# Layer 0 of a two-layer gated cross-attention kernel: top-12 threshold applied by GpSimd ahead of the exponential, scores and context prepared earlier

### What is the reference?

```python
x = x + tanh(g_xattn[0]) * L0_xattn(layernorm(x), ctx_1024, ctx_1024, ...)
x = x + tanh(g_ffn[0]) * L0_ffn(layernorm(x), w1, b1, w2, b2)   # 8 experts, one for each sample; 512 -> 2048 -> 512, gelu
...                                                              # layer 1
# L0_xattn: 16 heads of 32 columns
rel = einsum('bhqd,bhkd->bhqk', q, k) * scale                    # 512 queries x 120 keys
top_rel = top_k(rel, 12)[0]
threshold = top_rel[..., -1:]
attn = where(rel < threshold, -inf, rel)
attn = softmax(attn, axis=-1)
out = einsum('bhqk,bhkd->bhqd', attn, v)
return out @ Wo.T + bo
```

### What does the change do?

- Step `i`'s threshold is applied ahead of exp, by GpSimd (`cut`): four TENSOR_SCALARs write a penalty into `ex`, (score < 12th largest) x LOWEST, and one TENSOR_TENSOR adds the scores. ACT's exp then reads and writes `ex` and sums the rows itself (`accum_out`). DVE's mask (L719) and `p_done` are gone; those who waited for it wait for `e_done` or `cut_done`.
- `LAG` is 3: the scores run at `r = i - 2` (`k` = 13 on), the search at `r = i - 1` (`TOPK_AT`), the cut at `r = i`, exp at `r = i + 1`, transposes and value products at `r = i + 2` and `i + 3` as before. Five `sc`, `top1`, `top2` instead of three.
- Two value banks, `bV` = `bO` and `bT1`, in turn by tile. The second transposes move from `r` = 12 to `r` = 14 of a tile's count and use `bT0`; their halves go to `r` = 15.
- The context of the next sample is prepared in the turn before, at `r` = 18 (transposes, in `bP`), 20 (K) and 23 (V, in `bP`); the first one ahead of turn 0. `ao` gets its own tile, and the load of the next `cx` is issued at the turn's head behind that of `x`.
- The last five down quarters stand at `r` = 15, 18, 22, 24, 25. A turn has 43 stations. Two `hp` (hidden values before their split) instead of three.
- The loop has six turns; the seventh full turn stands behind it, without a next context.

```diff
-LAG = 1
+AO_T, WO_AT, RES_AT, NORM_AT, XT_AT, XLOW_AT = 8, 9, 10, 11, 14, 15
+CX_AT, K_AT, V_AT = 18, 20, 23
+LAG = 3
 FIRST = NM - LAG
+TOPK_AT = FIRST + 1
 REAR = NM - 1
-STATIONS = REAR + STEPS + 10
-DOWN_AT = [REAR + n for n in (1, 2, 3, 4, 5, 6, 8, 10, 11, 12, 14, 15, 16, 18, 19, 20)]
+STATIONS = REAR + STEPS + XLOW_AT - 3
+DOWN_AT = [REAR + n for n in (1, 2, 3, 4, 6, 7, 8, 10, 11, 12, 14, 15, 18, 22, 24, 25)]
-NSC = 3
+NSC = 5
...
+        ao = sb("ao", [P, D])
-        ao = cx
-        hp = [sb(f"hp{i}", [P, S]) for i in range(3)]
+        hp = [sb(f"hp{i}", [P, S]) for i in range(2)]
+        bV = [bO, bT[1]]
...
-            turn(0, None)
-            with eng.Fori(0, B - 1) as c:
-                turn(c + 1, c)
-            turn(None, B - 1)
+            turn(0, None, 1)
+            with eng.Fori(0, B - 2) as c:
+                turn(c + 1, c, c + 2)
+            turn(B - 1, B - 2, None)
+            turn(None, B - 1, None)
...
+                if nxt is not None:
+                    hold(cxt_ps, b, 1)
+                    sp.dma_start(cx[0:KEYS, :], io["ctx_1024"][nxt]).then_inc(ld_c, 16)
...
+                def cut(i):
+                    wait(pool, top_done, b, i + 1)
+                    if i >= 2:
+                        wait(pool, pt_ps, b, i - 1)
+                    pool.nop(nofuse=True)
+                    for j in range(HG):
+                        ins = nc.gpsimd.tensor_scalar(ex[i % 2][:, j, :], sc[i % NSC][:, j, :],
+                                                      top2[i % NSC][:, j, TOP - 9:TOP - 8], LOWEST, ALU.is_lt, ALU.mult)
+                    ins.then_inc(pen_done.sem, 1)
+                    wait(pool, pen_done, b, i + 1)
+                    nc.gpsimd.tensor_tensor(ex[i % 2][:], ex[i % 2][:], sc[i % NSC][:], ALU.add).then_inc(cut_done.sem, 1)
...
-                    for n in range(2 * NT):
-                        power(n)
+                    for k in range(STATIONS):
+                        r = k - REAR
+                        if k < NT:
+                            power(k)
+                        if 0 <= r < STEPS:
+                            cut(r)
+                        if (r - RES_AT) % 4 == 0 and 0 <= (r - RES_AT) // 4 < NT:
+                            power(NT + (r - RES_AT) // 4)
...
-                            wait(act, p_done, b, s - NSC + 1)
+                            wait(act, cut_done, b, s - NSC + 1)
                         nc.scalar.activation(sc[s % NSC][:], four(bS[:, 0:HG * KEYS]), ACT.Copy).then_inc(s_copy.sem, 1)
...
                         wait(act, nb_done, b, i + 1)
+                        wait(act, cut_done, b, i + 1)
                         for j in range(HG):
-                            ins = nc.scalar.activation(ex[i % 2][:, j, :], sc[i % NSC][:, j, :], ACT.Exp,
-                                                       bias=nb[:, i % 2, j:j + 1], scale=EXP0)
+                            h = i % NG * HG + j
+                            ins = nc.scalar.activation(ex[i % 2][:, j, :], ex[i % 2][:, j, :], ACT.Exp,
+                                                       bias=nb[:, i % 2, j:j + 1], scale=EXP0,
+                                                       accum_out=rsum[:, i // NG, h:h + 1])
                         ins.then_inc(e_done.sem, 1)
...
-                        wait(pe, p_done, b, i + 1)
+                        wait(pe, e_done, b, i + 1)
...
-                        if g == 0 and t:
-                            wait(pe, o_norm, b, t)
+                        if g == 0 and t >= 2:
+                            wait(pe, o_norm, b, t - 1)
...
-                            hold(p_done, s - NSC + 1)
+                            hold(cut_done, s - NSC + 1)
+                            hold(nb_done, s - NSC + 1)
...
-                            ins = vec.scalar_tensor_tensor(ex[i % 2][:, j, :], sc[i % NSC][:, j, :],
-                                                           top2[i % NSC][:, j, TOP - 9:TOP - 8], ex[i % 2][:, j, :],
-                                                           ALU.is_ge, ALU.mult, accum_out=rsum[:, t, h:h + 1])
-                        ins.then_inc(p_done.sem, 1)
```

More of the change, by code:

```diff
@@ L413, in mlp @@
                         nc.scalar.activation(w2x[0][:, i, :], w2r[i % 2][:], ACT.Copy, scale=WS).then_inc(w2_hi.sem, 1)
+                if c is None:
+                    for n in (CX_AT, K_AT, V_AT):
+                        context(b, n)
                 for k in range(STATIONS):
@@ L422, in turn @@
                         attention(k)
+                    if nxt is not None:
+                        context(nxt, k - REAR)
                     if c is not None and k >= NM:
@@ L487, in attention @@
                         ins.then_inc(k_ps.sem, 1)
[L488 removed]
+                    if n == V_AT:
                         for k in range(NK):
[L490 to L491 removed]
+                            product(bP[0:KEYS, :], lambda h: cxt[h][:, k, :], lambda h: wv[h][:, k, :], k, NK + 1)
+                        mm(bP[0:KEYS, :], lower[:, 0:KEYS], bow[:], start=False, stop=True).then_inc(v_ps.sem, 1)
+                def attention(k_):
+                    s, r = k_ - FIRST, k_ - REAR
                     if 2 <= k_ < 2 + NT:
@@ L608, in _, with turn @@
             dve.wait_ge(s_setup, 1)
-            def turn(b, c):
+            def turn(b, c, nxt):
                 chain.n = 0
```

167 lines of the change are left out of this document (84 added, 83 removed).

### What does the profiler show before the change?

How to read it: one execution, slowest core, us unless ns; L and a number is a source line. 1 busy time by engine, 2 the same in 40 slices (tenths; PEclk the granted TensorE clock), 3 DMA queues, 4 the chain that set the end, 5 groups by cost and what they waited for, 6 DMA issues and landing times. The chain is left out here.

```text
span 3311.4 us, 47624 instructions
## 1 busy us (share of the span) xinstructions
PE 2711.2 (82%) x15456; PEld 1505.6 (45%) x15456; DVE 1962.9 (59%) x5750; ACT 1333.0 (40%) x2643; POOL 380.7 (11%) x468
## 2 busy tenths in 40 slices
PE   3788888888888788889348888988879898887988
PEld 2544444453544444454125445463544546444463
DVE  4768575766857576674246555474655647465472
ACT  3454353635435363644253333333323334332332
POOL 1000000000000000000003021130312213031120
PEclk8698898989898898989659999999999999989999
DMA  2030211203031130303410000000000000000000
GB/s 73 1 118 14 92 53 58 87 10 122 14 100 45 59 86 32 104 10 121 151 55 1 16 14 17 13 1 17 13 17 13 17 1 13 17 13 17 13 1 13
DMA packets 66959, 135.03 MB, mean 41 GB/s; under 512 B 8137, under 2 KB 9161, under 8 KB 64688
## 3 DMA queue, kind: packets, MB, share of 16 engines
q1 hardware_dynamic: 62032, 123.23, 11.7%
q10 hardware_dynamic: 4224, 8.39, 0.7%
q0 software_dynamic: 480, 0.34, 0.1%
HBM read 106.77 MB, written 16.78 MB: 37 GB/s over the span
## 5 line engine op out<-in xcount | busy, mean ns | idle before, releaser
L441 PE MATMUL bM<-w2xl,hxh 128*128 128x512 f16 x512 | 217.1, 424 | 0.0
L440 PE MATMUL bM<-w2xh,hxh 128*128 128x512 f16 x512 | 216.8, 423 | 0.0
L442 PE MATMUL bM<-w2xh,hxl 128*128 128x512 f16 x512 | 215.5, 421 | 0.0
L299 POOL TENSOR_TENSOR rstd<-vare,half 128x1 f32<-128x1 f32 x64 | 42.5, 664 | 1454.7 <-DVE vare L627 1454.7
L369 ACT ACTIVATE sc<-bS 128x480 f32<-128x480 f32 x128 | 73.0, 570 | 299.1 <-PE bS L442 294.8
L521 PE MATMUL bO<-v,pt 120*128 120x32 f32 x1024 | 148.1, 292 | 47.8 <-DVE cx L691 47.8
L1271 ACT ACTIVATE l_qkth<-l_bT 128x512 f16<-128x512 f32 x128 | 76.5, 598 | 274.9 <-PE l_bT L1466 274.9
L521 PEld LDWEIGHTS bO<-v,pt 120*128 120x128 f32 x1024 | 147.2, 221 | 54.4 <-ACT pt L387 22.2
L702 DVE MAX8 top<-sc 128x8 f32<-128x120 f32 x512 | 107.2, 274 | 101.0 <-ACT sc L369 100.7
L1194 POOL TENSOR_TENSOR l_ex<-l_sc,l_smax 128x480 f32<-128x480 f32 x128 | 126.4, 987 | 334.4 <-DVE l_smax L1736 333.5
L379 ACT ACTIVATE ex<-sc,nb 128x120 f32<-128x120 f32 x512 | 160.4, 384 | 4.0
(11 more groups left out here) (412 smaller groups left out, 7643.9 us busy)
## 6 DMA issues: line engine op xcount, KB each, us to landing
w1r<-w SPq DMA_DIRECT2D x128, 256.0 KB, 2.7
w2r<-w SPq DMA_DIRECT2D x128, 256.0 KB, 2.6
xin<-x SPq DMA_DIRECT2D x8, 1024.0 KB, 5.8
xb<-xr SPq DMA_DIRECT2D x8, 1024.0 KB, 4.7
mid<-xb ACTq DMA_DIRECT2D x8, 1024.0 KB, 4.9
l_xin<-mid SPq DMA_DIRECT2D x8, 1024.0 KB, 6.0
out<-l_xo SPq DMA_DIRECT2D x8, 1024.0 KB, 4.2
l_xo<-L_ffn_w_fc SPq DMA_DIRECT2D x2, 1024.0 KB, 6.5
```

Of the source, the lines that this page charges most:

```text
L440: mm(out, lhs(0), rhs(0), start=(k == 0), stop=False)
L441: mm(out, lhs(0), rhs(1), start=False, stop=False)
L442: return mm(out, lhs(1), rhs(0), start=False, stop=(k == n - 1))
```

### How long did it take before?

| | us |
|---|---|
| median of three runs | 3313.79 (3300.41 to 3314.52) |
| the profiled execution | 3313.26 |
| its span | 3311.4 |
| PE busy | 2711.2 (82%) |
| DVE busy | 1962.9 (59%) |
| ACT busy | 1333.0 (40%) |
| POOL busy | 380.7 (11%) |

### What did the forecast say?

The vector engine's 5.4 us station was taken to hold up TensorE's 4.45; seven full turns (5 x 165 + 158.5 + 154.2) save 194 us and turn 0 saves 6, so 3313.3 - 200 = 3113 us, range 3072 to 3210.

### Did it help?

The edit saved 5.2% of the run time.

The changed kernel takes 3139.23 us (median of four runs, 3128.73 to 3147.49), the kernel before 3314.15 in the same comparison: ratio 0.9479, 95% interval 0.9433 to 0.9524. The forecast was 3113, its range 3072 to 3210 holds the result, and the direction is right.

A forecast was written before the change was run, and what follows sets the result against it.

The forecast's parts named there:

- The 165 us of a turn: Full layer-0 turn: front 58.6, rear 92.6, branch 8.7, left-over waits 5; 191.2 us before.
- the front's 58.6: Front of a full turn: 64.4 us less 5.8 for the context work moved to the rear.
- The branch's 8.7 us: Turn's end: TensorE's gap at the loop's branch, kept at 8.7 us in the sum.
- The other waits were 5: Full turn: 1.5 us as the pipe fills, 1 at each of two stations without down quarter, 1.5 in the tail.
- Rival (d): More than forecast: branch gap shrinks, 3 us x 5, turn 0 gains 11 more: 3070 and below; chance 0.05.
- the vector engine's station of 5.4 us is what TensorE waits for: Rear of a turn: the vector engine's station is 5.4 us, TensorE's own 4.45, so TensorE waits.
- the 31 us: Rear and end of a full turn: time per turn with TensorE idle or at its lower clock.
- GpSimd's cut: Rear stations: four TENSOR_SCALARs and one add take 2.8 us, 2.1 to 4.1, under TensorE's 4.45.
- Exp with row sums: ScalarE in the rear: row sums add 0.4 us per station, 0 to 0.9; 3.4 of 4.45 us, hidden.
- The shared ports: First five steps: cuts up to 0.42 us longer each for vector splits; 3113 if hidden, 3128 in the open.
- Rival (b): Rear: GpSimd and search exclude each other, 6 to 7.3 us a station, 3410 us; chance 0.06.
- Rival (a): Rear: the chain through ScalarE sets a station of 5.2 us, 3197 us, 3155 to 3250; chance 0.22.

The follow-up runs named there:

- The run with 5.46: Changed kernel with two more TENSOR_SCALARs and one more wait in each of GpSimd's cuts: 3312.12 us.
- the last try: Changed kernel with a lead of four and the next MLP's second weight tile split at the turn's end: 3123.21 us, ratio 0.942 to the kernel before.

### Why was the prediction right, and where it was not?

**The number.** Layer 0 was forecast to end 200 us earlier and ends 196.2 earlier: turn 0 by 8.0 (forecast 6), the seven full turns by 185.3 (194), the last MLP and what joins it by 2.9 (0). The profiled execution took 3128.73 us, 15.7 above the forecast: 3.8 of layer 0, and 11.7 of layer 1, which the sum left alone and which is longer by TensorE's busy time in unchanged code. The median, 3139.23, is another 10.5 above; no profile shows that execution, but the mean granted clock of the four runs goes with their times (0.929 and 0.928 in the two shorter ones, 0.924 and 0.923 in the longer).

**The 165 us of a turn** came out at 164.7 in the turn read here (163.0 to 169.0 in the loop), from errors that cancel. The bottom of the sum, 151.2 us, was taken for TensorE's work, but the front's 58.6 in it is a length and holds 2.9 of idle time (64.4 less 61.5), so the work in it is 148.3. TensorE is busy for 152.8: 4.5 more (151.3 in the two turns with a granted clock of 0.98). The branch's 8.7 us were kept, and 2.1 are there: 6.6 less. The other waits were 5 and these 2.9, and are 9.8 (11.9 idle in all): 1.9 more. That these come to nearly nothing is luck. Rival (d) had named the smaller gap at the branch, x landed before it, and the runs give that a part of the gap (2 to 2.7 us in the kernel before); its own terms, 3 us x 5 and 11, come to 3087 and not to 3070.

The largest of the waits is the fill of the pipe, 3.7 where 1.5 was allowed. The first cut took 4.77 us (894.52 to 899.29) and the first exp stands behind it, with a load of exp's table that the prediction did not have:

```profile
899.37 1.28 ACT L413 ACT_TABLE_LOAD   x1 [3.03 <-POOL ex L323]
```

In the kernel before the same load ran while the vector engine still searched (at 1012.05), since exp read the raw scores. Behind the cut it is 1.28 us of the chain.

**The step that failed** is "the vector engine's station of 5.4 us is what TensorE waits for". It was used to explain the 31 us, and the masking's 16.6 us a turn on the vector engine were to make TensorE the bound. The run with the mask back says 2.7 us a turn in the loop's mean (167.7 against 165.0), none of it idle time of TensorE (11.0 against 11.8). An engine's mean per station is no bound where buffers allow it to lag: its 126.8 us fit a turn of 167. The view of waits by who ended them would have told it beforehand: in the turn from 944.55 the masked `ex` had 7.3 us, of which the prediction quoted the longest, 3.97, and the branch, `xn` and the value bank had 20. And the vector engine itself sat idle ahead of its searches until the scores were copied, 100.7 us in layer 0 (the lines of the first MAX8, before and after: busy us, mean ns, idle time before and what ended it):

```profile
L702 DVE MAX8 top<-sc 128x8 f32<-128x120 f32 x512 | 107.2, 274 | 101.0 <-ACT sc L369 100.7
...
L757 DVE MAX8 top<-sc 128x8 f32<-128x120 f32 x512 | 106.0, 268 | 3.4 <-ACT sc L401 1.6 <-ACT nb L407 1.6
```

What had cost the time was those waits, the distance (scores handed out one station before their use), and the lower clock beside both: 77.7 of the 196 us. The forecast held because the waits were taken away in the same change, and the sum was made from what TensorE must do at its upper clock, not from the masking.

**GpSimd's cut** was put at 2.8 us, bounds 2.1 to 4.1; it is 3.96 from 908.48 to 912.44 (the end of the add), near the upper bound. A TENSOR_SCALAR over 120 columns takes 0.69, not 0.40, nearly the 0.73 of the two-input operation over 256 columns, and the add 1.20, not 0.99: the layer-1 subtraction that was to bound it has one column, repeated, as its second input, and the add a whole tile (POOL by line: ns minimum/median/maximum):

```profile
L319 POOL TENSOR_SCALAR ex<-sc,top x512: 677/688/1502, 75.8 to 1289.5; 128x120 f32<-128x120 f32 x171
...
L323 POOL TENSOR_TENSOR ex<-ex,sc x128: 1192/1200/1751, 78.6 to 1290.3; 128x480 f32<-128x480 f32 x128
```

That leaves 0.5 us below TensorE's station; where the vector engine's splits meet the cut, it is 4.4 from one cut's start to the next (899.27 to 903.65), and nothing is left. The run with 5.46 is past the edge. "Hidden" was right by a margin that the prediction thought three times as wide.

**Exp with row sums**: four exps now take 1.53 us from start to start of what follows (908.61 to 910.14), against 1.16. The 0.4 taken was right; that it is hidden fits the idle time of the run with the mask, which has no such sums in exp, but no run takes the sums alone away.

**The shared ports.** The prediction allowed the first five cuts of a turn up to 0.42 us each for the vector engine's splits. Both sides pay, and more: the four TENSOR_SCALARs of the turn's first cut, beside two such splits, take 3.49 us together, those of the fourth, which begin as a split ends, 2.68. In the timeline a split of `w2` that started during an add ended 0.55 us after the add did, 1.57 us long instead of 0.69:

```profile
906.85 1.20 POOL L323 TENSOR_TENSOR ex<-ex,sc 128x480 f32<-128x480 f32 x1
907.03 1.57 DVE L809 SCALAR_TENSOR_TENSOR w2xl<-w2r,w2xh 128x512 f16<-128x512 f32 x1
```

Over the whole layer these splits have 680/685/1726 ns (minimum, median, maximum) against 683/686/697 before. The searches have not changed: MATCH_REPLACE8 takes 268 ns in the mean, 270 before, and MAX8 268 and 273, 274 and 273 before. Rival (b) needed the searches to be held, and they are not. The Trainium skill, SBUF — State Buffer, section "Who interferes with whom", says that a vector instruction with two SBUF inputs contends with a GpSimd instruction that reads SBUF, and one with at most one such input, outside the two-port modes, does not. The trace agrees: the splits have two, the searches one (the eight values of a MATCH_REPLACE8 come by a MATCH_VALUE_LOAD ahead of it).

**Rival (a)** is real at a smaller distance (no lead: nine waits for `pt`), and all but closed by the lead: two waits, 2.7 us in a turn. The sign given for it, transposes that wait for exp at each station, is that of the longer cut (ten waits for `pt`, 16.3 us), not of the changed kernel.

### What carries over to other kernels?

Before an engine's load is called the bound, ask how far it may lag: compare its total over the stage with the stage's length, and look at the distance between a product and its use. A longer chain on a free engine and more lead are one change in two halves; here the first alone costs 87 us and both together gain 88 over neither, of which the lead alone has 64. Count what a wait costs with the clock: 15 us of idle time more in a turn came with 7 to 8 us more of busy time in two runs here. When a sum is built from what the bounding engine must do, a wrong story of the waits does less harm, but a wait that is removed together with others has no price until a run takes it away, or puts it back, alone.

### What had not been expected of the hardware

The gap at TensorE's loop branch was 8.3 to 8.8 us in the kernel before, 8.3 to 9.6 with the lead alone, 5.9 to 8.6 without the loads of the context and of x beside it, 3.3 to 3.7 in the kernel with the context in the front, and not the last to end in the changed one; it is not a constant of the branch.

Layer 1, with the same code, took 1717 to 1729 us in each of the nine profiles with GpSimd's cut in layer 0, and 1703 to 1708 in four of the five without (1718 in the fifth, the lead alone). Its short turns are 194.4 to 195.1 us in both groups; the long ones are mostly 198 in the second group (201 at most) and 198 to 204 in the first, with nearly the same waits and a lower granted clock. These are one profile of each kernel. Why layer 1 should remember layer 0 was not found, and at some 13 us it is as large as the gain of the last try.
